# Two gated mixture-of-experts stages of a decoder: projections issued eight blocks ahead of the router's weights, the down projection as three rounded products with the inner units moving

**Profiler page.** The page is one execution under the profiler, slowest core; times in us unless marked ns, Lnnn a source line. Parts: engine busy times, 40 slices in busy tenths (PEclk is TensorE's granted clock), DMA queues, the critical chain, the costliest instruction groups (busy, mean ns, idle before and its releaser), DMA issues. The chain is left out here.

```text
span 2803.0 us, 33231 instructions
## 1 busy us (share of the span) xinstructions
PE 2456.8 (88%) x12934; PEld 1591.3 (57%) x12934; DVE 1055.9 (38%) x1558; ACT 1997.9 (71%) x1864; POOL 104.2 (4%) x91
## 2 busy tenths in 40 slices
PE   4748888888888693499999999999999999999979
PEld 3632222222222282278777777887777777778768
DVE  5850000000000255544454454444544544444454
ACT  1529999999999612477678677676786777768731
POOL 0500000000000001000000000000000000000020
PEclk8859999999999896599999999999999999999979
DMA  2100000000000102000000000000000000000020
GB/s 32 37 3 1 1 1 1 1 1 1 1 1 1 52 1 57 2 1 1 4 1 1 5 1 1 4 1 5 0 1 5 1 1 4 1 2 1 1 64 8
DMA packets 37512, 21.56 MB, mean 8 GB/s; under 512 B 14128, under 2 KB 34352, under 8 KB 37232
## 3 DMA queue, kind: packets, MB, share of 16 engines
q1 hardware_dynamic: 37360, 19.31, 2.8%
HBM read 18.78 MB, written 0.52 MB: 7 GB/s over the span
## 5 line engine op out<-in xcount | busy, mean ns | idle before, releaser
L1817 DVE TENSOR_TENSOR hed_exps_low<-hed_exps,hed_exps_high 128x1024 fp32r<-128x1024 f32 x472 | 578.4, 1225 | 764.0 <-ACT hed_exps_high L1635 763.7
L767 ACT ACTIVATE loop_exps<-ps 128x1536 f32<-128x1536 f32 x544 | 733.4, 1711 | 26.6 <-PE ps L693 26.5
L1630 ACT ACTIVATE hed_exps<-ps,hed_minus 128x1024 f32<-128x1024 f32 x472 | 527.5, 1118 | 203.1 <-PE ps L1498 202.9
L1635 ACT ACTIVATE hed_exps_high<-ps,hed_minus 128x1024 fp32r<-128x1024 f32 x472 | 527.9, 1118 | 117.3 <-PE ps L1511 116.9
L702 PE MATMUL ps<-loop_exps,ctx_values 128*9 128x512 f32 x3264 | 428.4, 597 | 0.3 <-ACT loop_exps L767 0.3
L1511 PE MATMUL ps<-hed_exps_low,lat_z_rows_high 128*128 128x512 f32 x944 | 375.1, 397 | 1.1 <-issue 1.0
L1498 PE MATMUL ps<-hed_r_media_high,lat_z_cols_high 128*128 128x512 f32 x816 | 339.2, 416 | 39.9 <-ACT hed_exps_high L1635 25.3
L1511 PE MATMUL ps<-hed_exps_high,lat_z_rows_low 128*128 128x512 f32 x944 | 373.2, 395 | 0.0
L693 PEld LDWEIGHTS ps<-loop_query_rows,ctx_key_rows 32*128 32x128 f32 x1632 | 102.8, 182 | 476.4 <-ACT loop_exps L767 460.2
L1511 PE MATMUL ps<-hed_exps_high,lat_z_rows_high 128*128 128x512 f32 x944 | 370.8, 393 | 1.1 <-DVE hed_exps_low L1817 1.1
L693 PE MATMUL ps<-loop_query_rows,ctx_key_rows 32*128 32x512 f32 x1632 | 274.9, 498 | 81.9 <-ACT loop_exps L767 79.8
(11 more groups left out here) (349 smaller groups left out, 2004.5 us busy)
## 6 DMA issues: line engine op xcount, KB each, us to landing
ctxb_rows<-in_ctx SPq DMA_DIRECT2D x16, 192.0 KB, 2.4
mixb_picks_in<-in_picks SPq DMA_DIRECT2D x1, 1024.0 KB, 5.9
mixb_picks_in<-in_picks SPq DMA_DIRECT2D x1, 704.0 KB, 4.0
mixb_w_gate<-in_L_ffn_exp_gate SPq DMA_DIRECT2D x1, 704.0 KB, 5.8
mixb_w_up<-in_L_ffn_exp_up SPq DMA_DIRECT2D x1, 704.0 KB, 7.3
mix_w_down<-in_L_ffn_exp_down SPq DMA_DIRECT2D x1, 704.0 KB, 7.0
x<-in_x SPq DMA_DIRECT2D x1, 512.0 KB, 4.1
lat_w_q<-in_L_xattn_Wq SPq DMA_DIRECT2D x8, 64.0 KB, 1.9
```

The costliest lines, as they stand in the source:

```text
L767: nc.scalar.activation(exps[:, u % RING, :, :], ps[:, WIDE * (u % 2):WIDE * (u % 2) + WIDE, :], ACT.Exp).then_inc(s_exp, 1)
L1630: nc.scalar.activation(exps[t % 2][:, :], pair, ACT.Exp, bias=minus[:, 0:1]).then_inc(s_exp, 1)
L1635: nc.scalar.activation(high[t % 2][:, :], pair, ACT.Exp, bias=minus[:, 0:1]).then_inc(s_high, 1)
L1817: nc.vector.tensor_tensor(low[t % 2][:, :], exps[t % 2][:, :], high[t % 2][:, :].bitcast(F32), ALU.subtract).then_inc(s_low, 1)
```

**Starting point.**

| what | value |
|---|---|
| median of 3 runs | 2809.77 us (2808.34 to 2810.83) |
| the profiled execution's own time | 2804.85 us |
| its span in the trace | 2803.0 us |
| mean granted TensorE clock | 0.942 of full speed |
| TensorE busy (PE) | 2456.8 us (88%) |
| VectorE busy (DVE) | 1055.9 us (38%) |
| ScalarE busy (ACT) | 1997.9 us (71%) |
| GpSimd busy (POOL) | 104.2 us (4%) |

**Task.**

```python
def mixture0(x):                     # 8 experts of 176 units, top 2; 2 shared experts
    shared = sum(swiglu(x, sh_gate[i], sh_up[i], sh_down[i]) for i in range(2))
    probs = softmax(x @ gate_w)
    w, sel = top_k(probs, 2); w = w / w.sum(-1, keepdims=True)
    Wte = zeros((T, 8)).at[arange(T)[:, None], sel].add(w)
    routed = sum(Wte[:, e:e+1] * (silu(x @ exp_gate[e]) * (x @ exp_up[e]) @ exp_down[e]) for e in range(8))
    return shared + routed

def mixture1(x):                     # 32 experts of 64 units in 4 groups, top 8; 1 shared expert of 128 units
    scores = sigmoid(x @ gate_w.T)   # choose 2 groups by their best two, then the 8 best experts, by scores + bias
    topk_w = scores at the 8 chosen / (their sum + 1e-20) * 2.5
    final = sum over the chosen of topk_w * (silu(x @ expert_gate.T) * (x @ expert_up.T) @ expert_down.T)
    return final + the shared expert's own gated product

x = x + mixture0(layernorm(x))       # third stage
x = x + mixture1(layernorm(x))       # sixth and last stage
```

**Modification.** Both mixtures are laid out anew:

- The shared blocks come first, and gate and up projections run eight blocks (LAG) ahead of the route, the weighing and the down projection. The product of Silu and up is kept in a ring of ten tiles; it is weighed in place once the route is there. While VectorE routes, it also does the products of blocks 0 to 3, between the routing steps.
- The down projection is three products of rounded parts, with the weights of a 128-unit block stationary and the hidden values moving in two halves of 512. ScalarE writes the high part of the hidden values, VectorE the low part. The result stands with features on the partitions, so that at the end it is copied out of PSUM, turned back by eight transposes and added to x in two halves.
- The weights are split in chunks of four blocks, high parts on ScalarE and low parts on VectorE; the down weights are split as well. GpSimd has no work in these stages any more. The conversion of picks moves from VectorE to ScalarE, ahead of the router's sigmoid or exponential.
- Mixture 1 gets its weights with features on the partitions from the host, so its 51 turns on TensorE and their copies go. The loads come in another order.

```diff
...
-    select(nc, step, s_vec, prob, order, larger, equal, rank, 2)
+    compare(nc, step, s_vec, prob, order, larger, equal)
+    product(0)
+    rank_of(nc, step, s_vec, order, larger, equal, rank, 2)
+    low_down()
+    product(1)
+    split_low(0)
     step(nc.vector.tensor_tensor(weights[:, :, :], prob[:, :, :], rank[:, :, :], ALU.mult), s_vec)
     step(nc.vector.tensor_reduce(total[:, :], weights[:, :, :], AX.X, ALU.add), s_vec)
     step(nc.vector.reciprocal(total[:, :], total[:, :]), s_vec)
+    product(2)
+    split_low(1)
     step(nc.vector.tensor_tensor(weights[:, :, :], weights[:, :, :], total[:, :].unsqueeze(2).to_broadcast([P, NT, E]), ALU.mult), s_vec)
...
+    product(3)
+    split_low(2)
+    low_part(2)
...
+    LAG = 8
+    CHUNK = 4
+    NB = LAG + 2
+    order_of = list(range(ROUTED, NH)) + list(range(ROUTED))
     rows_of = [P] * NH
     if not layer:
-        rows_of[-1] = 2 * HID - 2 * P
+        rows_of[SHARED - 1] = 2 * HID - 2 * P
+    width = NH * P if layer else (E + 2) * HID
+
+    chunks = [(ROUTED * P, width)] + [(lo * P, min(lo + CHUNK, ROUTED) * P) for lo in range(0, ROUTED, CHUNK)]
...
+        hidden = [b.sb(f"hidden{n}", [P, T]) for n in range(NB)]
...
-                @block.gpsimd
-                def _(pool):
-                    for n, ((high, low), source) in enumerate(split):
-                        pool.wait_ge(s_high, n + 1)
-                        nc.gpsimd.tensor_tensor(low, source, high.bitcast(F32), ALU.subtract).then_inc(s_low, 1)
...
-                        for n in range(3 * NH):
-                            if n % NH == 0:
-                                pe.wait_ge(s_raw[n // NH], 2 * 16)
-                            if n >= 4:
-                                pe.wait_ge(s_w_kept, n - 3)
-                            nc.tensor.transpose(ps[:, 4 + n % 4, 0:P], raw[:, n // NH, n % NH, :], ident[:, :]).then_inc(s_w_turned, 1)
...
+                    split = CHUNK * P
+                    for g, name in enumerate(("gate", "up")):
+                        sp.dma_start(w_in[:, g, ROUTED * P:NH * P], a[f"mix1_shared_{name}"]).then_inc(s_in[0], 16)
+                        sp.dma_start(w_in[:, g, 0:split], a[f"mix1_expert_{name}"][:, 0:split]).then_inc(s_in[0], 16)
+                    sp.dma_start(router[:, :], a["mix1_router"]).then_inc(s_load, 16)
+                    sp.dma_start(router_bias[:, :], spread(a["L1_ffn_gate_bias"])).then_inc(s_load, 16)
+                    sp.dma_start(order[:, :, :], a["order4"]).then_inc(s_load, 16)
+                    for g, name in enumerate(("gate", "up")):
+                        sp.dma_start(w_in[:, g, split:ROUTED * P], a[f"mix1_expert_{name}"][:, split:ROUTED * P]).then_inc(s_in[1], 16)
+                    sp.dma_start(picks_in[:, :, :], a["picks1"]).then_inc(s_picks, 16)
+                    sp.dma_start(w_down[:, SHARED:NH, :], a["mix1_expert_down"].rearrange("(n p) d -> p n d", p=P)).then_inc(s_w_down, 16)
...
+                def project(i, g):
+                    n, k = order_of[i], rows_of[i]
+                    for c in range(2):
+                        for m, (wp, xp) in enumerate(((w_high, xn_high), (w_low, xn_high), (w_high, xn_low))):
+                            last = nc.tensor.matmul(ps[0:k, 2 * g + c, :], wp[:, g, n * P:n * P + k], xp[:, c * HALF:(c + 1) * HALF],
+                                                    start=m == 0, stop=m == 2)
+                    return last
...
+                def gate(i):
+                    pe.wait_ge(s_w_low, chunk_of(i) + 1)
+                    if i:
+                        pe.wait_ge(s_silu, i)
+                    project(i, 0).then_inc(s_gate, 1)
+
+                def up(i):
+                    if i:
+                        pe.wait_ge(s_prod, i)
+                    project(i, 1).then_inc(s_up, 1)
...
+                def route(i):
+                    n = order_of[i]
+                    if i > SHARED:
+                        pe.wait_ge(s_hidden, i - SHARED)
+                    for c in range(2):
+                        last = nc.tensor.matmul(ps[:, 4 + c, :], picks[:, n, :], route_rows[:, c * HALF:(c + 1) * HALF], start=True, stop=True)
+                    last.then_inc(s_route, 1)
...
+                def down(i):
+                    k = rows_of[i]
+                    pe.wait_ge(s_split_low, i + 1)
+                    for c in range(2):
+                        for n, (wp, hp) in enumerate(((w_down_high, hidden_high), (w_down_low, hidden_high), (w_down_high, hidden_low))):
+                            last = nc.tensor.matmul(ps[:, 6 + c, :], wp[0:k, i, :], hp[i % 2][0:k, c * HALF:(c + 1) * HALF],
...
+                for i in range(NH):
+                    gate(i)
+                    if i == LAG:
...
-                        for t in range(NT):
-                            last = nc.tensor.matmul(bank[:, 6 * HALF + t * P:6 * HALF + (t + 1) * P], hidden[n % 2][0:k, t * P:(t + 1) * P],
-                                                    w_down[0:k, n, :], start=False, stop=n == NH - 1 and t % 4 == 3, skip_group_check=True)
-                        last.then_inc(s_down, 1)
...
+                    if i >= LAG + SHARED:
+                        route(i - LAG)
+                    up(i)
+                    if i == 1:
+
+                        pe.wait_ge(s_exp_out, 1)
+                        pe.wait_ge(s_d_low, 1)
+                    if 2 <= i <= SHARED + 1:
+                        down(i - 2)
+                    if i > LAG + SHARED:
+                        down(i - LAG - 1)
+                for i in range(NH - LAG, NH):
+                    route(i)
+                    if i == NH - LAG:
+                        down(i - 1)
+                    elif i >= NH - LAG + 2:
+                        down(i - 2)
+                down(NH - 2)
+                down(NH - 1)
+                pe.wait_ge(s_out_a, 1)
+                pe.wait_ge(s_out_v, 1)
+                for t in range(NT):
+                    last = nc.tensor.transpose(turned[:, t * P:(t + 1) * P], columns_out[:, t * P:(t + 1) * P], ident[:, :])
+                    if t % 4 == 3:
+                        last.then_inc(s_back, 1)
...
+                def high_part(n):
+                    lo, hi = chunks[n]
+                    chunk_loaded(act, n)
+                    nc.scalar.activation(w_high[:, :, lo:hi], w_in[:, :, lo:hi], ACT.Copy).then_inc(s_w_high, 1)
...
+                high_part(1)
+                act.wait_ge(s_picks, 16)
+                nc.scalar.activation(picks[:, :, :], picks_in[:, :, :], ACT.Copy).then_inc(s_picks_kept, 1)
+                prob = scratch["prob"]
...
+                for i in range(NH):
+                    k = rows_of[i]
+                    act.wait_ge(s_gate, i + 1)
+                    if i >= 2:
+                        act.wait_ge(s_prod, i - 1)
+                    nc.scalar.activation(silu[i % 2][0:k, :], bank[0:k, 0:T], ACT.Silu).then_inc(s_silu, 1)
+                    if i < NC - 2:
+                        high_part(i + 2)
+                    if i == 0:
+                        act.wait_ge(s_w_down, (2 if layer else 3) * 16)
+                        if not layer:
+                            act.wait_ge(s_zeroed, 1)
+                        nc.scalar.activation(w_down_high[:, :, :], w_down[:, :, :], ACT.Copy).then_inc(s_d_high, 1)
+                    if 1 <= i <= SHARED:
+                        split_high(i - 1)
+                    if i >= LAG + SHARED:
+                        split_high(i - LAG)
+                for i in range(NH - LAG, NH):
+                    split_high(i)
+                act.wait_ge(s_down, NH)
+                nc.scalar.activation(columns_out[:, 0:HALF], ps[:, 6, :], ACT.Copy).then_inc(s_out_a, 1)
...
+                def product(i):
+                    k = rows_of[i]
+                    dve.wait_ge(s_silu, i + 1)
+                    dve.wait_ge(s_up, i + 1)
+                    if i >= NB:
+                        dve.wait_ge(s_split_low, i - NB + 1)
+                    nc.vector.tensor_tensor(hidden[i % NB][0:k, :], silu[i % 2][0:k, :], bank[0:k, T:2 * T], ALU.mult).then_inc(s_prod, 1)
...
+                def low_down():
+                    dve.wait_ge(s_d_high, 1)
+                    nc.vector.tensor_tensor(w_down_low[:, :, :], w_down[:, :, :], w_down_high[:, :, :].bitcast(F32), ALU.subtract).then_inc(s_d_low, 1)
...
+                def split_low(i):
+                    k = rows_of[i]
+                    dve.wait_ge(s_split_high, i + 1)
+                    if i >= 2:
+                        dve.wait_ge(s_down, i - 1)
+                    nc.vector.tensor_tensor(hidden_low[i % 2][0:k, :], hidden[i % NB][0:k, :], hidden_high[i % 2][0:k, :].bitcast(F32), ALU.subtract).then_inc(s_split_low, 1)
...
+                def weigh(i):
+                    dve.wait_ge(s_prod, i + 1)
+                    dve.wait_ge(s_route, i - SHARED + 1)
```

(165 more changed lines are left out.)

185 lines of the change are left out of this document (74 added, 111 removed).

**Predicted.** TensorE was to bound the loop, VectorE the tail. From weights at 2719, 9.6, 7, 32 and 24 us led to about 2792; mixtures gain 6 to 7 and about 8, half-clock blocks return about 2: 2797 us, range 2786 to 2808.

**Effect.** The kernel needs nearly the same time, 0.38% less.

| what | before | after |
|---|---|---|
| median of 6 runs | 2808.86 us (2803.39 to 2810.83) | 2797.27 us (2793.76 to 2801.90) |
| ratio to before | 1 | 0.9962 (95% interval 0.995 to 0.9975) |
| the profiled execution: own time, span | 2804.85, 2803.0 us | 2798.31, 2796.5 us |

The account below looks back on a forecast made before the run.

Parts of the forecast that it names:

- The steady block falls from 5.02 to about 4.6 us: Routed block on TensorE, mixture 1: down projection 1.38 us instead of 1.79, so 4.61 us a block in place of 5.02.
- That is worth up to 0.41 us in each of 31 blocks: Down projection as six matmuls: 0.41 us off each of 31 blocks, 13 us if TensorE bounded them all.
- The weights come about 40 us into mixture 1, the picks' load costing some 4 of them: Head of mixture 1: weights at 2719 with five blocks projected, a later landing of the picks adding some 4 us.
- A tail of eight blocks at VectorE's pace, 24 us in all: Eight blocks without projections, VectorE-bound at 2.45 us each; with last split, down product, turning back and addition 24 us.
- So mixture 1 gains 6 to 7 us and mixture 0 about 8: Mixture 1's last addition at about 2792 instead of 2798.7, gaining 6 to 7 us; mixture 0 about 8 by the same count.
- The way to lose: TensorE stays at half clock through the heads: TensorE idles between VectorE's steps in heads and tails, five blocks twice as long per mixture: 2822 us; slower 0.09.
- The forecast's 2 us for such blocks: In the new heads of the mixtures, blocks at half clock were to give back about 2 us.
- GpSimd's subtractions slow the routing: Routing in the head: one 256-column step took 5.0 us beside GpSimd's subtractions, now removed; some 7 of 19 us go.

**Why the prediction was right in its number and wrong in part of its reasons.**

The kernel went from 2808.86 to 2797.27 us, and 2797 was forecast. The main cause is read from the lengths of the two mixtures in the traces, one execution of each kernel. Projecting eight blocks ahead of the router's weights shortens them by 8 to 9 us together. The new layout (weights laid out by the host, splits on VectorE in place of GpSimd, shared blocks first) shortens them by 6. The rounded down projection, which was to save time, lengthens them by 6 to 9, so that it nearly eats up what running ahead wins. With all three the mixtures took 216.0 us in place of 221.3. These 5.3 us are about half of the 11.6 us between the medians; that the other half came as well, so that the time fell on the forecast, was luck.

The numbers behind it:
- With two blocks ahead instead of eight (and the products of the third and fourth block moved out of the routing), the mixtures took 224.7 us, 8.7 more, and the kernel 2808.5 us. With plain float32 down projections the same step cost 8.4 us (207.2 to 215.6).
- With the down projection alone put back to plain float32 they took 207.2 us, 8.8 less. With eight one-column matmuls put ahead of mixture 0 in both kernels, to move TensorE's code, it was 208.0 against 214.1.
- With both undone they took 215.6 us, 5.7 less than before the change.
- Two traces of kernels that differ only by the eight small matmuls give mixtures 0.6 to 2.0 us apart.

Point by point, where the head of a mixture lasts until the routes stand in SBUF, the middle until its last projection, and the tail until its last addition:
- *The steady block falls from 5.02 to about 4.6 us.* Right: 4.53, as the down projection's six rounded matmuls took 1.36 us and its plain ones 1.79.
- *That is worth up to 0.41 us in each of 31 blocks.* Here the reason failed. TensorE bounds only the blocks of the middle. In mixture 1 the middle is 3.0 us shorter with rounded products than with plain ones (35.3 against 38.3), in mixture 0 0.5. The price is the split: the down weights' low part on VectorE inside the routing (2.43 us), one VectorE pass of 1.22 us and one ScalarE pass of 1.06 for each block, and the turning back. TensorE's program waits for that low part ahead of the third block: it stood still for 2.72 us in mixture 0 and 2.40 in mixture 1, and its next matmuls took 0.63 us in place of 0.39 (0.67 of full clock granted between 985 and 990). The heads ended 1 to 3 us later than with plain products, and the tails took 27.8 us in mixture 0 and 28.6 in mixture 1, against 24.5 in both. Without projections to hide them, VectorE's two passes per block and its waits for the route are longer than the plain product's 0.46 + 1.78 us on TensorE.
- *The weights come about 40 us into mixture 1, the picks' load costing some 4 of them.* Right: they came after 40.9 us. The router's product was done at 2688.7, the sigmoid ran at 2693.89, with the conversion of the picks (the 0/1 matrix) and a table load ahead of it on ScalarE and another table load behind it. With the conversion moved behind the second block's Silu the weights came after 37.4 us and mixture 1 was 3.5 us shorter in the trace; the kernel's time, 2797.5 us, didn't show it.
- *A tail of eight blocks at VectorE's pace, 24 us in all.* Mis-sized by 4 to 5 us: 27.8 in mixture 0 and 28.6 in mixture 1. In mixture 1 this is all that the forecast missed: it put the last projection 89 us behind the stage's start, where it came after 88.7, and the whole mixture at 113 us, where it took 117.3. VectorE's pace of two passes per block held, at 1.14 us each, but two waits of 1.14 and 1.19 us for the route and a block at lower clock in mixture 1 (0.69 granted between 2770 and 2775) came on top, and the end is a chain of five steps on three engines: last split, down product, copy, turning back, addition, 5.8 us in mixture 1.
- *So mixture 1 gains 6 to 7 us and mixture 0 about 8.* Too much: 2.7 and 2.6 us in the pair of traces, 3.7 and 2.9 in the pair with the small matmuls added. The number came out nevertheless, because the medians lie further apart (11.6 us; 9.4 against a later set of runs of the kernel before, 2806.66) than the mixtures explain. The profiled pair differs by 6.5 us, of which 5.8 are the mixtures and the output's store. Part of the rest is the spread of executions, which goes with the granted clock: 47 later runs of the kernel before took 2809.3 us on average at 0.940 (8 runs), 2805.9 at 0.942 (14) and 2799.8 at 0.945 (2). At 0.942 the changed kernel took 2799.1 us on average (4 runs), 6.8 less than the kernel before. Its other two runs had 0.944 and 0.945. How much of the 11.6 us this makes stays open, as the clocks of the kernel before are not on record for its first six runs, and so does whether the change itself brings a higher clock. With the small matmuls in both kernels the medians lie only 3.3 us apart: the mixtures give 6.7 there, and five passes of the untouched loop between them take 3.4 back (935.1 us before, 938.5 after).
- *The way to lose: TensorE stays at half clock through the heads.* It came in small part: in mixture 1 the projections of the second and the third block took 4.57 and 4.52 us, where those of a later one took 2.73. The forecast's 2 us for such blocks stand unmeasured, as no run separates them. With two blocks ahead TensorE stood idle while VectorE routed, was granted 0.50 of full clock (1.2 GHz) afterwards, and its next blocks ran at that. With eight ahead it had 1.00 from 2710 to 2770. Keeping TensorE busy through the routing is thus probably part of what running ahead buys; how large a part was not measured by itself.
- *GpSimd's subtractions slow the routing.* Right: the 256-column step fell from 5.02 to 0.43 us, two 512-column steps of mixture 0 from 4.3 to 0.7. The Trainium skill, "GPSIMD Engine Reference", section "Specifications", names a contention of GpSimd's SBUF interface with VectorE instructions that read two SBUF inputs or use a two-port mode. These durations agree for the steps with two inputs. The relief didn't show as an earlier end of the routing, which now also carries products and splits: the weights came at 37.2 and 40.9 us, not at 29.5 and 33.6.

A step that the prediction didn't have: the place of TensorE's code. The kernel with plain down projections was 8 us slower than the changed kernel although its mixtures were 8.8 us shorter, because five passes of the untouched latent-attention loop between the mixtures took 954.6 us instead of 939.2. In each pass TensorE waited a second time behind the jump back, 1.15 to 2.09 us. Eight one-column matmuls ahead of mixture 0, 32 instructions, removed that wait, brought the five passes to 937.5 us and took the kernel from 2804.9 to 2792.9 us. The Trainium skill, "Runtime: NRT & Kernel Launch", section "Instruction fetch mechanics", says that instructions come in blocks of 16 KiB, fetched in order, and that a taken branch to a block that isn't held makes the engine wait for its fetch. The trace agrees: TensorE waited 2.1 to 2.7 us at each jump back, and the instructions came in 122 packets for 2.00 MB in the kernel before, 16 KiB each. By its timing the second wait is for the next packet: in all five passes a packet of instructions starts 0.3 to 0.9 us behind the first wait, and the second wait ends 1.35 to 1.44 us after it is in. With the code moved such a packet still came, and TensorE did not wait. That the loop's head then lies further from the end of its block is inferred; no row gives addresses.

**What to carry to other kernels.**

Work that is issued ahead has to be finished later: count the tail, where the overlapped work is gone, with its own limiting engine, before trading TensorE time for passes on VectorE. Judge one part of a change by the length of its stage in the trace as well as by the kernel's time; going back to the plain down projection looked 8 us worse, and once the code of an untouched loop lay elsewhere it was 4 us better than the changed kernel, 7 with that kernel's code moved as well. In a kernel with loops, look for issue waits behind the jump back whenever the number of instructions ahead of the loop has changed.

**What the runs showed of the hardware that was not expected.**

- 32 TensorE instructions far ahead of a loop changed five of its passes from 954.6 to 937.5 us. About half of that is the second waits, 8.7 us. Right behind such a wait the matmuls took 0.63 us in place of 0.39, with 0.50 of full clock granted from 1928 to 1930, and TensorE's busy time in the five passes was 914.5 us with the waits and 906.3 without.
- Executions of one and the same kernel spread by 10 us and more with the granted clock: 2809.3 us on average at 0.940, 2799.8 at 0.945.
- A VectorE instruction over 256 columns took 5.02 us beside GpSimd's subtractions and 0.43 without them; one with a single input 2.49 and 0.28.
- Each of ScalarE's two table loads in the head of mixture 1 took 1.28 us in the changed kernel, one ahead of the sigmoid and one ahead of the first Silu, and both stand on the chain that ended last.
